# Four routed batches, three tile lists and the first expert tiles begun inside the attention's last step

### What is the reference?

```python
x = layernorm(x + attention(x))                       # 4096 tokens
logits = xt @ Wg.T;  top1 = argmax(logits, axis=-1)   # 8 experts
xhat = (xt - mean) * rsqrt(var + 1e-5)
for e in range(8):                                    # a token keeps only its own expert's row
    h = gelu((xhat * s[e] + b[e]) @ W1[e] + b1[e])
    y += (top1 == e)[:, None] * (h @ W2[e] + b2[e])
x = layernorm(x + y)
```

### Which lines change?

- Four batches of 16, 8, 6 and 2 windows instead of three; three tile lists of 8, 8 and 24 tiles instead of two of 12 and 28.
- VectorE's routing operations for steps 20 to 35 stand in one table, between steps; a list is made in two halves. The factor chains no longer stand one operation at a time between the operations of a step. The loop ends at step 20 instead of 24.
- The first eight tiles get memory of their own (it was the projections' weights), so that they are loaded once the last values product is done; the next eight once the attention is done with its buffers.
- The pads are written when the last batch is counted, before the last list is made.
- TensorE and ScalarE run pair iteration 0 inside attention step 35.
- The inverse deviation's power on GpSimd, with one refining step on VectorE, becomes 11 small integer and Newton operations on VectorE. The groups are (0,2), (2,4), (4,8), (8,12), (12,16), (16,18), (18,20) pairs, and a group may be stored from the third iteration after its last pair on, without the bound of 8.

```diff
-    BATCHES = ((0, 20), (20, 28), (28, 32))
+    BATCHES = ((0, 16), (16, 24), (24, 30), (30, 32))
-    TILES = (12, 28)
+    TILES = (8, 8, 24)
+    LISTED_AFTER = (1, 2, NB)
...
-        tiles = sb("tiles", [P, NT, RW])
+        first_tiles = sb("first_tiles", [P, TILES[0], RW])      # over the projections' weights
+        other_tiles = sb("other_tiles", [P, NT - TILES[0], RW])
...
-        LOOP_A = (4, 24)
-        SCALE_AT = 27
-        SCATTER_AT = 28
+        LOOP_A = (4, 20)
+        RANKS_AT = (21, 28, 33, 35)
+        PAIRS_FROM = NW + 3
+        SCALED_AT = {24: (0, 6), 25: (6, 11), 26: (11, 16), 31: (16, 20), 32: (20, 24), 34: (24, 30)}
+        SCATTERED_AT = {25: (0, 3), 26: (3, 6), 27: (6, 9), 28: (9, 12), 29: (12, 14), 30: (14, 16),
+                        32: (16, 18), 33: (18, 21), 34: (21, 24)}
...
-        GROUPS = ((0, 4), (4, 8), (8, 12), (12, 16), (16, 18), (18, 19), (19, 20))
-        FINALS_FROM = 8
+        GROUPS = ((0, 2), (2, 4), (4, 8), (8, 12), (12, 16), (16, 18), (18, 20))
-                now = [x for x in left if i >= FINALS_FROM and GROUPS[x[0]][1] <= i - 3][:3]
+                now = [x for x in left if GROUPS[x[0]][1] <= i - 3][:3]
...
@@ sync
             sp.wait_ge(scattered[0], 16 * BATCHES[0][1])
+            sp.wait_ge(v_in_psum, NW)
+            load_tiles(0)
+            sp.wait_ge(lists_ready, 2)
+            sp.wait_ge(scattered[1], 16 * (BATCHES[1][1] - BATCHES[1][0]))
             sp.wait_ge(turned_scores_in_psum, NW)
-            load_tiles(0, 0)
-            sp.wait_ge(lists_ready, 2)
+            load_tiles(1)
+            sp.wait_ge(pads_ready, 1)
             (the eight pads)
-            sp.wait_ge(scattered[1], 16 * (NW - BATCHES[0][1]))
+            sp.wait_ge(lists_ready, 3)
+            sp.wait_ge(scattered[2], 16 * (NW - BATCHES[2][0]))
             sp.wait_ge(padded_dram, 16 * (EXPERTS + 1))
-            load_tiles(1, TILES[0])
+            load_tiles(2)
@@ gpsimd
-            def power(g):
-                ...
-                pool.tensor_tensor(yrs[:, a:b], yvar[:, a:b], half_power[:, 0:b - a], ALU.pow).then_inc(ypower_ready, 1)
@@ scalar
             for i in range(NW + 4 - PAIRS_FROM, PAIRS):
+                pair_steps(i)
+                if i == NW + 4 - PAIRS_FROM:
+                    act.wait_ge(ln_ready, NB)
+                    act.wait_ge(centred, NW)
+                    for w in range(*BATCHES[-1]):
                         scale(w)
@@ vector
+            def between_steps(t):
+                if t == 20: route(0)
+                if t == 21: find_places(0); factors(0, 0, 4)
+                if t == 22: factors(0, 4, 9)
+                if t == 23: factors(0, 9, FACTOR_STEPS)
+                if t == 24: scale_first_layer(0)
+                if t in (25, 26): list_tiles(0, t - 25)
+                if t == 27: route(1)
+                if t == 28: find_places(1); factors(1, 0, 3)
+                if t == 29: factors(1, 3, 8)
+                if t == 30: factors(1, 8, FACTOR_STEPS); scale_first_layer(1)
+                if t == 31: select_parts(); list_tiles(1, 0)
+                if t == 32: route(2); list_tiles(1, 1); fold_first_bias()
+                if t == 33: find_places(2); factors(2, 0, FACTOR_STEPS)
+                if t == 34: route(3)
+                if t == 35:
+                    take_ranks(3)
+                    dve.wait_ge(ranks_taken, NB)
+                    dve.tensor_copy(pad_at[:], base[:, NB, :]).then_inc(pads_ready, 1)
+                    find_places(3); factors(3, 0, FACTOR_STEPS)
+                    list_tiles(2, 0); list_tiles(2, 1)
...
-            def refine(g):
+            def normalise(g):
+                dve.wait_ge(ystat_ready, part.stop)
+                dve.tensor_scalar(yvar[:, part], ystat[:, part, 1], EPS, None, ALU.add).then_inc(y_newton, 1)
+                for k in range(NEWTON_STEPS):
+                    dve.wait_ge(y_newton, first + k + 1)
+                    newton_of(k, yvar[:, part], yrs[:, part], ytmp[:, part]).then_inc(y_newton, 1)
                 (then yshift, then_inc(yrs_ready, 1))
             for i in range(PAIRS):
                 finish(i)
                 for g, (a, b) in enumerate(GROUPS):
-                    if b == i and b < PAIRS - 1: refine(g)
+                    if b == i + 1: normalise(g)
@@ tensor
+                if not steady and t == PAIRS_FROM:
+                    pe.wait_ge(probs_ready, 2 * NW)
+                    turn_tiles(0)
...
+                if not steady and t == RANKS_AT[-1]:
+                    pe.wait_ge(residual_ready, NW)
+                    ranks(NB - 1)
+                if not steady and t >= PAIRS_FROM:
+                    pair_steps(t - PAIRS_FROM)
```

More of the change, by code:

```diff
@@ L132, in windowed_attention_then_top1_experts @@
         x_part = [sb(f"x_part{i}", [P, KC, 2, P], fp32r) for i in range(2)]
-        w_part = [[sb(f"{n}_part{i}", [P, KC, width], fp32r) for i in range(2)] for n, width in (("wq", HID), ("wk", HID), ("wv", WVW))]
+        with ExitStack() as projections:
+            w_part = [[projections.enter_context(nc.sbuf_tensor(f"{n}_part{i}", [P, KC, width], fp32r)) for i in range(2)]
+                      for n, width in (("wq", HID), ("wk", HID), ("wv", WVW))]
+        first_tiles = sb("first_tiles", [P, TILES[0], RW])
+        sb("spare1", [P, 2 * KC * (2 * HID + WVW) - TILES[0] * RW])
         rows = sb("rows", [P, NW, RW])
@@ L413, in windowed_attention_then_top1_experts @@
         scaled = sem("scaled")
-        scattered = [sem("scattered0"), sem("scattered1")]
+        scattered = [sem(f"scattered{i}") for i in range(3)]
         padded_dram = sem("padded_dram")
-        loaded = [sem(f"loaded{i}") for i in range(TILES[1] // 2)]
+        loaded = [sem(f"loaded{i}") for i in range(SLOT_PAIRS)]
         tileT_in_psum = sem("tileT_in_psum")
@@ L555, in _, with load_tiles @@
             attention_steps(sp, step, first=0)
-            def load_tiles(part, first):
+            def load_tiles(part):
                 for j in range(TILES[part]):
-                    i = first + j
-                    at = sp.value_load(tile_row[0:1, i:i + 1], min_val=0, max_val=DUMMY)
-                    sp.dma_start(tiles[:, i, :], sorted_dram[bass.ds(at, P), :]).then_inc(loaded[j // 2], 16)
+                    t = sum(TILES[:part]) + j
+                    at = sp.value_load(tile_row[0:1, t:t + 1], min_val=0, max_val=DUMMY)
+                    sp.dma_start(tile_rows(t, 0, RW), sorted_dram[bass.ds(at, P), :]).then_inc(loaded[(t // 2) % 8 if part < 2 else j // 2], 16)
             sp.wait_ge(lists_ready, 1)
             sp.wait_ge(scattered[0], 16 * BATCHES[0][1])
+            sp.wait_ge(v_in_psum, NW)
+            load_tiles(0)
+            sp.wait_ge(lists_ready, 2)
+            sp.wait_ge(scattered[1], 16 * (BATCHES[1][1] - BATCHES[1][0]))
             sp.wait_ge(guard_ready, NW)
@@ L656, in step @@
                     pool.memset(w2[:], 0.0).then_inc(late_const, 1)
[L657 to L660, removed]
+                if not steady and t in SCATTERED_AT:
+                    pool.wait_ge(places_ready, 1 if t <= NW else 2)
+                    for w in range(*SCATTERED_AT[t]):
                         scatter(w)
@@ L703, in _ @@
             attention_steps(pool, step, first=0, split=2 * SLOTS, between=lambda: pool.wait_ge(other_sums_in_table, 16 * (ROUNDS - 1)))
-            for k in range(1, NB):
+            for k in (2, 3):
                 pool.wait_ge(places_ready, k + 1)
@@ L720, in scatter_out @@
                 pool.indirect_dma_start(out_dram.rearrange("b s d -> (b s) d"),
-                                        bass.IndirectOffsetOnAxis(ap=tiles[:, t, HID + 1:HID + 2].bitcast(i32), axis=0),
-                                        tiles[:, t, 0:HID], None, bounds_check=B * S - 1, oob_is_err=False).then_inc(stored, 16)
+                                        bass.IndirectOffsetOnAxis(ap=tile_rows(t, HID + 1, HID + 2).bitcast(i32), axis=0),
+                                        tile_rows(t, 0, HID), None, bounds_check=B * S - 1, oob_is_err=False).then_inc(stored, 16)
             for i in range(PAIRS):
-                for g, (a, b) in enumerate(GROUPS):
-                    if b == i:
-                        power(g)
                 for g, t in FINALS[i]:
                     scatter_out(t)
-            power(len(GROUPS) - 1)
             for g, t in LAST_FINALS:
@@ L818, in scale, with keep_tiles, hidden, keep_hidden @@
                 act.activation(tokens_of(w), tokens_of(w), ACT.Copy, scale=ln_factor[:, 1, w:w + 1]).then_inc(scaled, 1)
+            def keep_tiles(i):
+                act.wait_ge(tileT_in_psum, i + 1)
+                need(act, hidden_in_psum, i - 1)
+                copy(xT[:, i % 2, :], ps[:, i % 2, :]).then_inc(tileT_ready, 1)
+            def hidden(i):
+                act.wait_ge(hidden_in_psum, i + 1)
+                need(act, hT_in_psum, i - 1)
```

(175 more changed lines are left out.)

69 lines of the change are left out of this document (28 added, 41 removed).

### Where does the old version spend its time?

One profiled execution on the slowest core, in us unless ns is written; L12 is line 12 of the kernel. 1 busy time (PEld: TensorE's weight loads), 2 busy tenths in 40 slices (PEclk: granted clock), 3 DMA queues, 4 the chain that ended last, 5 costly groups with the idle time before them and its releaser, 6 DMA issues.

```text
span 433.0 us, 12474 instructions
## 1 busy us (share of the span) xinstructions
PE 349.6 (81%) x4437; PEld 289.3 (67%) x4437; DVE 272.7 (63%) x759; ACT 224.2 (52%) x515; POOL 212.5 (49%) x367
## 2 busy tenths in 40 slices
PE   4899899999999999999999969976616979967000
PEld 3767788878888888888887858754405868756000
DVE  7895566766766766766769887778572347737410
ACT  3434655755755755755754547767312527756200
POOL 5162324534534434434445233976783312788873
PEclk9999999999999999999999999999555789999555
DMA  8744740000000000000001100111136434622120
GB/s 252 229 157 123 228 147 26 3 25 24 1 24 23 1 24 23 1 24 24 0 26 48 42 2 2 42 67 52 41 106 202 171 105 130 215 89 71 58 89 0
DMA packets 27969, 31.58 MB, mean 73 GB/s; under 512 B 5183, under 2 KB 25882, under 8 KB 27931
## 3 DMA queue, kind: packets, MB, share of 16 engines
q1 hardware_dynamic: 20246, 18.22, 14.6%
q0 software_dynamic: 3456, 8.66, 5.5%
q10 hardware_dynamic: 4230, 4.22, 2.9%
HBM read 20.96 MB, written 11.17 MB: 74 GB/s over the span
## 4 chain that ended last, share of the span: by engine, by line
PE 53%; DVE 19%; POOL 9%; issue 8%; SPq 5%; ACT 3%; DMA 1%; POOLq 0%; DVEq 0%; ACTq 0%
DVE row_max_t L1190 10%; PE ps L1439 9%; PE ps L1402 8%; PE ps L1364 7%; PE ps L1394 7%; POOL out_dram L720 6%; PE ps L1422 4%; PE ps L1416 3%; PE ps L1386 2%; PE ps L1406 2%; PE ps L1598 2%; SPq L560 2%; PE ps L1667 2%; PE ps L1683 1%; POOL yrs L715 1%
## 5 line engine op out<-in xcount | busy, mean ns | idle before, releaser
L863 ACT ACTIVATE probs<-ps 128x1024 f32<-128x1024 f32 x64 | 62.1, 1022 | 61.7 <-PE ps L1406 61.7
L1190 DVE TENSOR_REDUCE row_max_t<-ps 128x16 f32<-128x2048 f32 x31 | 70.9, 2288 | 25.5 <-PE ps L1394 25.3
L644 POOL TENSOR_TENSOR attn_t<-num_t,rden_t 128x256 f32<-128x256 f32 x32 | 19.9, 623 | 58.4 <-DVE rden_t L1221 58.4
L1402 PE MATMUL ps<-q_slots,k_slots 32*128 32x256 f32 x512 | 41.4, 407 | 8.8 <-DVE row_max_t L1190 7.6
L629 POOL TENSOR_TENSOR bounds_t<-guard_t,bounds_t 128x16 f32<-128x16 f32 x32 | 7.1, 223 | 79.8 <-DVE guard_t L1202 79.7
L720 POOL DMA_INDIRECT out_dram<-tiles x40 | 39.6, 989 | 12.2 <-issue 10.2
L751 ACT ACTIVATE pvT_t<-ps 128x512 f32<-128x512 f32 x34 | 20.3, 598 | 41.2 <-PE ps L1416 38.5
L1394 PE MATMUL ps<-k_slots,q_slots 32*128 32x128 f32 x1056 | 38.7, 283 | 3.7 <-DVE dg L1042 1.3
L1394 PEld LDWEIGHTS ps<-k_slots,q_slots 32*128 32x128 f32 x1056 | 32.5, 186 | 9.7 <-issue 6.9
L608 POOL DMA_INDIRECT sorted_rows<-rows,place_i x32 | 31.4, 981 | 15.4 <-ACT rows L818 8.6
L1321 DVE SCALAR_TENSOR_TENSOR tiles<-tiles,ps 128x256 f32<-128x256 f32 x40 | 18.1, 478 | 31.1 <-PE ps L1683 31.1
(11 more groups left out here) (272 smaller groups left out, 802.8 us busy)
## 6 DMA issues: line engine op xcount, KB each, us to landing
tiles<-sorted_rows SPq DMA_DIRECT2D x40, 136.0 KB, 2.2
table<-rest_sums SPq DMA_DIRECT2D x4, 1088.0 KB, 6.6
xs<-in_L_attn_x_dram SPq DMA_DIRECT2D x16, 256.0 KB, 2.8
rows<-in_L_attn_x_dram ACTq DMA_DIRECT2D x4, 1024.0 KB, 7.6
sorted_rows<-pad_rows SPq DMA_DIRECT2D x9, 136.0 KB, 1.8
out_dram<-tiles POOLq DMA_INDIRECT x40
w<-in_L_ffn_W_dram SPq DMA_DIRECT2D x2, 256.0 KB, 8.3
w<-in_L_ffn_W_dram SPq DMA_DIRECT2D x1, 512.0 KB
```

Source lines behind the costliest of these rows:

```text
L863: act.activation(probs[:, 2 * h:2 * h + 2, :], ps[:, 2 * h:2 * h + 2, :], ACT.Exp).then_inc(probs_ready, 1)
L1190: dve.tensor_reduce(row_max[:], ps_all, op=ALU.max, axis=AX.X).then_inc(max_ready, 1)
L1402: mm(ps[:, u, 2 * c * P:(2 * c + 2) * P], k_slots[quad(u), s, c, :], q_slots[quad(u), s, c, :, :].rearrange("p a n -> p (a n)"), start=Tru ...
```

### How long did it take before?

| what | value |
|---|---|
| median of 3 runs | 434.76 us (434.42 to 437.31) |
| the profiled execution's own time | 434.74 us |
| its span in the profile | 433.0 us |
| TensorE busy | 349.6 us, 81% |
| VectorE busy | 272.7 us, 63% |
| ScalarE busy | 224.2 us, 52% |
| GpSimd busy | 212.5 us, 49% |
| last attention output product ends | about 314.8 us |
| indirect stores of the output (GpSimd) | 40, of 0.99 us each |

### What did the forecast say?

Tile arrivals for TensorE, then GpSimd's output stores, bound the kernel: iteration 11 at 354 us, 41 us of stores to 395, 6 for landing, 2 for waits, span near 403, plus 1.7: 404.7. Likeliest 406 us, between 399 and 417.

### Did it help?

New time over old: 0.9647, so faster.

The changed kernel takes 420.34 us (median of 4, 417.85 to 421.41) where the kernel before takes 434.59 us; the ratio is 0.9647, 95% interval 0.9598 to 0.9696. The forecast was 406 us, 399 to 417: right in direction, twice the gain that came, and 3.3 us short at its upper end. The profiled execution took 421.41 us and has a span of 419.6 us; it is the slowest of the four, so the two profiles differ by 13.4 us where the medians differ by 14.25.

A forecast was written before the change was run, and what follows sets the result against it.

The forecast's parts named there:

- an unbroken train of stores on GpSimd: Output stores after the attention: from iteration 11, at about 354 us, 32 stores follow in a row, to 395 us.
- GpSimd sets the end, and what counts is how early the stores begin: After the attention: TensorE is done near 400 us, so GpSimd's forty stores, 1.28 us each, 51 us in all, decide.
- 32 stores in a row take 41 us: Output stores on GpSimd from iteration 11 on: no gaps between them, ending at 395 us.
- Iteration 11 comes at about 354 us: Pair iterations: pair 0 starts at about 317 us, TensorE reaches pair 8 near 345, stores of tiles 0 to 7 fall in iterations 5 to 8.
- landing 0.2 more: End of the span: the forecast allowed 6 us for the last store's landing.
- the 2 us of waits already allowed for: End of the span: 2 us added for waits, beside the store train and the last landing.
- 1 to 2 us: Inside the attention: added because the list made in halves stalls TensorE more often, though each stall is shorter.
- The list in halves: Tile list inside the attention: made in one piece it held TensorE up 3.69 us; in halves each stall about half.
- The powers leave GpSimd: Inverse deviations: VectorE's Newton chains, some 2.4 us per group, nearly fit beside its 2.0 of 2.65 us per pair.

### Why the forecast had the direction right and the gain twice too large

The main cause of the outcome: in both kernels the end comes 22.6 us after the moment at which VectorE begins its last normalisations, for twelve output stores in a row and the landing of the last one. This moment moved from 410.40 to 397.01 us, by 13.39, and the span fell by 13.4. The forecast had instead priced an unbroken train of stores on GpSimd. The tail of 22.6 us, or 22.7, stands in every profile in which VectorE normalises tiles 28, 30, ... 38. With only tiles 36 and 38 left to it no store waits for VectorE: from tile 16 on the train runs with gaps of at most 0.4 us, and the end comes with it, 6.3 us sooner.

**"GpSimd sets the end, and what counts is how early the stores begin": the second half is the step that failed first.** With no store allowed before iteration 8 the changed kernel takes 418.7 us, the same as with stores 9 us earlier (ratio 0.9641 against 0.9647). With only the new store schedule in the kernel before, the first store comes 12.0 us earlier and the time falls by 4.3 us, to 430.5. The first half did hold for the kernel before, but by another way than the forecast's: VectorE's last operations need the powers, GpSimd made them, and each stood in its program behind stores. VectorE waited 3.74 us for the last power but one and 2.87 us for the last, which began at 408.86 right behind a store. So the 0.89 us of idle time ahead of tile 28 was no measure of what held it. With the power back on GpSimd in the changed kernel it is 0.88 us again; with the powers on VectorE it is 6.5.

**"32 stores in a row take 41 us" from iteration 11 on: wrong by 7.0 us.** Each store did cost 1.29 us, but the train has a gap of 6.53 us ahead of tile 28 (0.30 of it the normal issue), and two small ones. VectorE normalises tile 28 only behind the last two groups' statistics and Newton chains, the chains of small operations that now make a group's inverse deviations. With VectorE left only tiles 36 and 38, and the pads early in both, the time falls from 416.8 to 410.5 us. The diff kept the line that deals tiles to VectorE, and the forecast never asked when VectorE's program gets there.

**"Iteration 11 comes at about 354 us" and stores follow at once: wrong by 11.5 us.** Iteration 8 was forecast near 345 and came at 353.6; iteration 11 began at 361.7. Its first tile was stored at 365.5: ScalarE's program puts that tile's normalisation (at 364.10) behind iteration 11's own Gelu and copies, and these behind TensorE's first layer. Three things made iteration 8 late. Pair 0 began at 322.1 and not 317. The loads of the second list did not begin at 317 but at 324.9, behind scatters that wait for the step in which VectorE lists tiles and folds the bias; the pads then ended at 343.6 and not 335. And TensorE stood 2.92 us for the first tile behind them; with the pads ahead of the second list that wait is gone and the time falls from 420.3 to 416.8 us.

The sum of it: the forecast span was 403. Tile 8 late by 11.5, gaps in the train 7.0, landing 0.2 more, and the 2 us of waits already allowed for taken off, give 419.7; measured is 419.6.

**The cost on VectorE inside the attention, "1 to 2 us": right at first, then too low.** The last row maximum begins at 290.69 us where it began at 288.99, 1.7 later; the last window's residual at 317.99 where it was 314.99, 3.0 later, as the bias fold and the second list stand together in step 32. The list in halves did what was forecast: from 225 us on, TensorE's longest wait for a row maximum is 1.54 us and no longer 3.69.

**"The powers leave GpSimd": right, and worth less than it looked.** With the power back on GpSimd the changed kernel takes 422.1 us, 1.8 more. The Newton chain of a group is 13 operations of mostly 0.16 to 0.17 us at a pitch of 0.2: 2.5 to 2.8 us for 4 numbers per partition and 2.6 to 2.7 us for 8. At the end three of them lie on the path: VectorE works from 380.45 to 397.01 us with no wait that the profile shows, and the three chains are 8.0 us of it. The Trainium skill, "VectorE: DVE Perf Modes", section "Rules for kernel authors", says of chained operations to reduce their count, not their semaphores. The trace agrees on the count, since half the numbers make the chain hardly shorter; no run here leaves semaphores out.

**Where the 13.4 us did come from.** Iteration 8 begins 5.0 us earlier (358.6 to 353.6): the last list's first tile lands at about the same time, 350.3 and 351.0, but sixteen tiles and not twelve are loaded by then, as eight were loaded during the attention, so two pair iterations of 2.7 us fewer lie behind it. Another 6.0 us came between iteration 8 and the last second layer. Of that, 3.63 us was a stall of TensorE at 387.0 us in the kernel before. There the third power waited on GpSimd behind eleven stores, VectorE and ScalarE waited for the power, and TensorE for ScalarE. It is gone also with the store schedule alone: that stretch is then 35.3 us and not 40.1, which is where that run's gain comes from. The last 2.3 us are a shorter way from the last second layer to VectorE's last start (11.7 to 9.4 us). With the power back on GpSimd, in the new groups, this way is 11.1 us, so 1.7 of the 2.3 come from the powers' move; the other 0.6 may be the two end groups in place of three, which no run isolates. The 5.0 us are read from the two traces only.

The Trainium skill, "DMA: Bandwidth & Descriptors", section "Issuing engine by pattern", gives indirect transfers to GpSimd, and this kernel follows it. All forty output stores are then on one engine at 1.29 us each, and the order of its program decides what they wait for.

### What carries over to other kernels?

When an engine works through a backlog, ask of each of its waits when that wait would be met if the backlog were gone, and whether what releases it is itself fed by that engine; the idle time shown (0.89 us here) is not the slack of what releases it. Before pricing a train of operations from its start, find in the program the last producer that the train needs, and count what is still queued behind it: here twelve stores stood behind one VectorE operation. A queue that serves several purposes is worth reading for idle stretches: the pads fitted into one and gave 3.5 us.

### What did the runs show of the hardware that was not expected?

The executions of the changed kernel spread over 3.6 us (417.85 to 421.41), and those of the changed kernel with only VectorE's late tiles dealt anew over 4.0 us (412.96 to 416.96). With the pads ahead of the second list the spread is 1.2 us, and with both edits 0.8 us. In single profiles the first tile of the last list released TensorE at 348.3 us (no store before iteration 8), 348.9 (tiles dealt anew), 349.6 (power on GpSimd) and 351.0 (the changed kernel); the program of the loads and pads is the same in all four. The pads themselves took 8.0 to 8.8 us on the queue, and the first load behind them began 2.6 us after their end in three of the profiles and 3.95 us after in the changed kernel's. So part of the spread lies in the pads and the way from them to the first loads; what varies there was not tried.
